# Attention steps and feed-forward steps in two loops in place of one interleaved loop

### What is the reference?

```python
# x: (8, 128, 256); queries, keys and values come from x1 = x + mixer(x)
scores = jnp.where(allowed, scores, -inf)           # 8 heads, 256 keys
p = jax.nn.softmax(scores)                          # Exp
o = (p @ v) @ Wo.T                                  # attention_out, 256 wide

def _bitlinear(x, w):                               # per token: max of |x|, round, matmul
    scale = 127.0 / max(max(abs(x)), EPS)
    return (round(x * scale) / scale) @ w_quant.T

h = gelu(_bitlinear(o, w1))                         # 256 -> 1024, exact gelu
x = x1 + _bitlinear(h, w2)                          # 1024 -> 256
```

### What was edited?

The loop of B + 3 steps becomes a loop of B + 1 attention steps and, behind it, a loop of B + 1 feed-forward steps, on TensorE, ScalarE and VectorE alike. In the second loop the hidden layer alternates between banks 1, 2 and 3, 4, and the transposed rounded hidden layer between banks 5 and 6. The evacuation of the latter goes from VectorE to ScalarE. Waits that tied the two halves are dropped, and the feed-forward waits now ask that all attention work on the bank is done.

```diff
             keys_out(0)
             keys_out(1)
             exps(0)
-            for n in range(B + 3):
+            for n in range(B + 1):
                 s = n % 2
-                if 0 <= n - 2 < B:
-                    act.wait_ge(s_xt, n - 1)
-                    if n >= 4:
-                        act.wait_ge(s_h, n - 3)
-                    nc.scalar.copy(xqT[:, s, :, :].rearrange("p k n -> p (k n)"),
-                                   bank[:, 7, 0:P].bitcast(BF16)).then_inc(s_xte, 1)
-                if 0 <= n - 1 < B:
+                if n:
...
-                if 0 <= n - 2 < B:
-                    if n >= 4:
-                        act.wait_ge(s_gq, 2 * n - 6)
-                    act.wait_ge(s_h, n - 1)
-                    nc.scalar.activation(hid[:, s, :], bank[:, 3:5, :].rearrange("p a n -> p (a n)"),
-                                         ACT.Gelu, scale=back[:, 0, n - 2:n - 1]).then_inc(s_gelu, 1)
                 if n + 1 < B:
                     exps(n + 1)
+
+            def ffn_rows(m):
+
+                act.wait_ge(s_xt, m + 1)
+                if m >= 2:
+                    act.wait_ge(s_h, m - 1)
+                nc.scalar.copy(xqT[:, m % 2, :, :].rearrange("p k n -> p (k n)"), bank[:, 7, 0:P].bitcast(BF16)).then_inc(s_xte, 1)
+
+            ffn_rows(0)
+            for m in range(B + 1):
+                if m + 1 < B:
+                    ffn_rows(m + 1)
+                if m < B:
+                    act.wait_ge(s_h, m + 1)
+                    if m >= 2:
+                        act.wait_ge(s_gq, 2 * m - 2)
+                    h0 = 1 + m % 2 * 2
+                    nc.scalar.activation(hid[:, m % 2, :], bank[:, h0:h0 + 2, :].rearrange("p a n -> p (a n)"),
+                                         ACT.Gelu, scale=back[:, 0, m:m + 1]).then_inc(s_gelu, 1)
+                if m:
+                    act.wait_ge(s_gt, m)
+                    if m >= 3:
+                        act.wait_ge(s_f, m - 2)
+                    nc.scalar.copy(gqT[:, 1 - m % 2, :], bank[:, 6 - m % 2, :].bitcast(BF16)).then_inc(s_gte, 1)
...
-            for n in range(B + 4):
+            for n in range(B + 1):
...
-                if 0 <= n - 4 < B:
-                    m = n - 4
-                    dve.wait_ge(s_f, m + 1)
-                    if m >= 2:
-                        dve.wait_ge(s_out[s], 16 * (m // 2))
-                    nc.vector.scalar_tensor_tensor(o_out[:, s, :], bank[:, 0, 0:DM], back[:, 1, m:m + 1], x1[:, m, :],
-                                                   ALU.mult, ALU.add).then_inc(s_fin, 1)
...
                     quantised(ao_sb[:, 1 - s, :], xq[:, n - 1, :], xr[:, 1 - s, :], 0, n - 1, s_xq)
-                if 0 <= n - 3 < B:
-                    m, t = n - 3, 1 - s
-                    dve.wait_ge(s_gt, m + 1)
+            for n in range(B + 1):
+                s = n % 2
+                if n < B:
+                    dve.wait_ge(s_gelu, n + 1)
+                    if n >= 2:
+                        dve.wait_ge(s_gt, n - 1)
+                    if n:
+                        dve.wait_ge(s_gq, 2 * n)
+                    quantised(hid[:, s, :], gq[:, s, :], gr, 1, n, s_gq)
+                if n:
+                    m, t = n - 1, 1 - s
+                    dve.wait_ge(s_f, m + 1)
                     if m >= 2:
-                        dve.wait_ge(s_f, m - 1)
-                    nc.vector.tensor_copy(gqT[:, t, :], bank[:, 6, :].bitcast(BF16)).then_inc(s_gte, 1)
-                if 0 <= n - 2 < B:
-                    dve.wait_ge(s_gelu, n - 1)
-                    if n >= 4:
-                        dve.wait_ge(s_gt, n - 3)
-                    if n >= 3:
-                        dve.wait_ge(s_gq, 2 * n - 4)
-                    quantised(hid[:, s, :], gq[:, s, :], gr, 1, n - 2, s_gq)
+                        dve.wait_ge(s_out[t], 16 * (m // 2))
+                    nc.vector.scalar_tensor_tensor(o_out[:, t, :], bank[:, 0, 0:DM], back[:, 1, m:m + 1], x1[:, m, :],
+                                                   ALU.mult, ALU.add).then_inc(s_fin, 1)
...
-                                if n >= 4 and g == 2:
-                                    pe.wait_ge(s_gelu, n - 3)
...
-                if n >= 3:
-                    pe.wait_ge(s_fin, n - 2)
...
-                pe.wait_ge(s_o, 2 * min(m + 2, B))
+                pe.wait_ge(s_aoe, B)
+                if m:
+                    pe.wait_ge(s_xte, m)
...
-                        if q == 1 and n >= 4:
-                            pe.wait_ge(s_gte, n - 3)
...
             def hidden(m):
 
                 pe.wait_ge(s_xte, m + 1)
-                pe.wait_ge(s_max, 8 * min(m + 4, B))
+                pe.wait_ge(s_max, 8 * B)
+                if m >= 2:
+                    pe.wait_ge(s_gelu, m - 1)
                 for c in range(2):
                     for k in range(KD):
-                        last = nc.tensor.matmul(bank[:, 3 + c, :], xqT[:, m % 2, k, :], w1q[:, k, c * 512:(c + 1) * 512],
+                        last = nc.tensor.matmul(bank[:, 1 + m % 2 * 2 + c, :], xqT[:, m % 2, k, :], w1q[:, k, c * 512:(c + 1) * 512],
                                                 start=k == 0, stop=k == KD - 1)
                 last.then_inc(s_h, 1)
 
             def rounded(m):
 
                 pe.wait_ge(s_gq, 2 * m + 2)
-                pe.wait_ge(s_pte, 4 * min(m + 4, B))
+                pe.wait_ge(s_pte, 4 * B)
+                if m >= 2:
+                    pe.wait_ge(s_gte, m - 1)
                 for c in range(FFT):
-                    last = nc.tensor.transpose(bank[:, 6, c * 64:(c + 1) * 64].bitcast(BF16),
+                    last = nc.tensor.transpose(bank[:, 5 + m % 2, c * 64:(c + 1) * 64].bitcast(BF16),
                                                gq[:, m % 2, c * P:(c + 1) * P], identb[:])
                 last.then_inc(s_gt, 1)
...
-                pe.wait_ge(s_klo, min(m + 6, B))
-                pe.wait_ge(s_ote, min(m + 3, B))
+                pe.wait_ge(s_klo, B)
+                pe.wait_ge(s_ote, B)
+                if m:
+                    pe.wait_ge(s_fin, m)
...
-            for n in range(B + 3):
+            for n in range(B + 1):
                 if n + 1 < B:
                     scores(n + 1)
-                if 0 <= n - 2 < B:
-                    ffn_input(n - 2)
-                if 0 <= n - 1 < B:
+                if n:
                     attended(n - 1)
                 if n < B:
                     probabilities(n, 0, 2)
                 if n + 2 < B:
                     keys(n + 2)
-                if 0 <= n - 1 < B:
+                if n:
                     attention_out(n - 1)
                 if n < B:
                     probabilities(n, 2, 4)
-                if 0 <= n - 2 < B:
-                    hidden(n - 2)
-                if 0 <= n - 3 < B:
-                    rounded(n - 3)
-                if n < B:
                     weighted(n)
-                if 0 <= n - 3 < B:
-                    ffn_output(n - 3)
+            ffn_input(0)
+            for m in range(B + 1):
+                if m + 1 < B:
+                    ffn_input(m + 1)
+                if m < B:
+                    hidden(m)
+                if m:
+                    rounded(m - 1)
+                    ffn_output(m - 1)
```

More of the change, by code:

```diff
@@ L1511, in attention_out @@
                 pe.wait_ge(s_ote, m + 1)
[L1512 to L1515, removed]
                 for k in range(KD):
```

### Where does the old version spend its time?

The page is one execution under the profiler, slowest core; times in us unless marked ns, Lnnn a source line. Parts: engine busy times, 40 slices in busy tenths (PEclk is TensorE's granted clock), DMA queues, the critical chain, the costliest instruction groups (busy, mean ns, idle before and its releaser), DMA issues.

```text
span 529.8 us, 9523 instructions
## 1 busy us (share of the span) xinstructions
PE 468.6 (88%) x3499; PEld 388.5 (73%) x3506; DVE 344.0 (65%) x672; ACT 243.3 (46%) x491; POOL 159.3 (30%) x147
## 2 busy tenths in 40 slices
PE   5899999799999999999999969589982389888875
PEld 2479888689798898988988858468760278777753
DVE  1886798874855867558475455066775366788665
ACT  0253433334434344334343342342642388999931
POOL 0685999400000000000000078875762740000000
PEclk9999999899999999999999979799986599899995
DMA  8366114141141321512300082000000110000000
GB/s 271 157 202 212 42 40 158 40 149 71 46 169 40 100 98 43 194 40 71 127 0 1 1 299 71 20 10 12 10 11 30 50 45 1 2 11 20 12 12 30
DMA packets 14619, 38.64 MB, mean 73 GB/s; under 512 B 2869, under 2 KB 6457, under 8 KB 14208
## 3 DMA queue, kind: packets, MB, share of 16 engines
q1 hardware_dynamic: 13184, 35.98, 19.4%
q0 software_dynamic: 1408, 2.33, 1.8%
HBM read 36.96 MB, written 2.23 MB: 74 GB/s over the span
## 4 chain that ended last, share of the span: by engine, by line
PE 61%; DVE 10%; ACT 10%; POOL 7%; issue 7%; DMA 3%; SPq 1%; DVEq 0%; POOLq 0%; ACTq 0%
PE bank L1295 6%; PE bank L1275 6%; PE bank L1277 5%; PE bank L1278 5%; PE bank L1343 5%; PE bank L1310 4%; POOL ysq L532 3%; ACT nwt L734 3%; PE bank L1376 3%; PE bank L1324 3%; PE bank L1323 3%; PE bank L1322 3%; PE bank L1311 3%; PE bank L1312 3%; PE bank L1334 2%
## 5 line engine op out<-in xcount | busy, mean ns | idle before, releaser
L532 POOL TENSOR_TENSOR ysq<-ysq 128x1024 f32<-128x1024 f32 (+2 forms) x24 | 35.0, 1460 | 214.4 <-ACT ysq L662 213.2
L888 DVE TENSOR_TENSOR_SCAN decay<-dec_b,con 128x1024 f32<-128x1024 f32 x32 | 73.4, 2338 | 0.8 <-DMA dec_b<-dec_scratch 0.8
L928 DVE TENSOR_TENSOR ysum<-bank,xd 128x512 f32<-128x512 f32 x32 | 22.1, 691 | 65.1 <-PE bank L1343 34.9
L599 ACT COPY bcT<-bank 128x512 f32<-128x512 f32 x64 | 37.5, 587 | 58.1 <-PE bank L1278 58.1
L1376 PE MATMUL bank<-woutT,y_T 128*128 128x257 f32 x256 | 64.0, 408 | 0.0
L1376 PEld LDWEIGHTS bank<-woutT,y_T 128*128 128x128 f32 x256 | 52.5, 208 | 10.7 <-issue 2.9
L1275 PE MATMUL bank<-h0hi,wbc_hi 128*128 128x512 f32 x128 | 52.1, 407 | 3.6 <-DVE wbc_lo L899 3.1
L629 ACT ACTIVATE sz<-bank 128x512 f32<-128x512 f32 x32 | 19.1, 598 | 77.8 <-PE bank L1312 68.5
L1277 PE MATMUL bank<-h0lo,wbc_hi 128*128 128x512 f32 x128 | 50.5, 394 | 0.0
L1278 PE MATMUL bank<-h0hi,wbc_lo 128*128 128x512 f32 x128 | 50.3, 393 | 0.0
L916 DVE TENSOR_TENSOR gT<-bank,decay 128x512 f32<-128x512 f32 x64 | 40.9, 683 | 13.2 <-PE bank L1295 12.8
(11 more groups left out here) (235 smaller groups left out, 1079.0 us busy)
## 6 DMA issues: line engine op xcount, KB each, us to landing
dec_b<-dec_scratch SPq DMA_DIRECT2D x32, 512.0 KB, 5.0
wbc<-in_wbc SPq DMA_DIRECT2D x8, 512.0 KB, 3.5
wxz<-in_wxz SPq DMA_DIRECT2D x8, 512.0 KB, 3.5
woutT<-in_woutT SPq DMA_DIRECT2D x1, 2080.0 KB, 11.4
x<-in_x SPq DMA_DIRECT2D x2, 512.0 KB, 5.1
kv_new<-in_w SPq DMA_DIRECT2D x1, 1024.0 KB, 8.0
w_in<-in_w SPq DMA_DIRECT2D x1, 1024.0 KB, 10.0
newkv_scratch<-kvrow SPq DMA_DIRECT2D x8, 128.0 KB, 1.7
```

Of the source, the lines that this page charges most:

```text
L888: nc.vector.tensor_tensor_scan(decay[:, h, :], dec_b[:, h, :], eye, 0.0, ALU.mult, ALU.add).then_inc(s_scan, 1)
```

### How long did it take before?

| | before |
|---|---|
| median of 3 runs | 536.47 us (533.27 to 536.97) |
| the profiled execution | 531.65 us, span 529.8 us |
| TensorE busy, whole span | 468.6 us (88%) |
| VectorE / ScalarE busy | 344.0 us (65%) / 243.3 us (46%) |
| matmuls that weight V with probabilities (L1548), 400 to 530 us | 256 of them, 49.7 us |
| ScalarE loads of a function table, 400 to 530 us | 12, 1283 ns each |
| Gelu on 128 x 1024 (L784) | 8, 1114 ns each |
| Exp of one head (L734) | 64, 498 ns each |

### Did it help?

The kernel now needs 2.2% more time.

The changed kernel takes 546.08 us (median of 4 runs, 544.99 to 550.43) against 535.63 us (median of 4 runs, 533.27 to 536.97) for the kernel before. By the medians it is 10.5 us slower, a ratio of 1.020. The ratios given with an interval are formed from all fast executions of both kernels, six of the changed one here: 1.0224, with a 95% interval of 1.0167 to 1.0281. The profiled execution of the changed kernel is its slowest, 550.43 us with a span of 548.6 us, so its trace shows about 4 us more than the median does. That of the kernel before is its fastest, 4 us under its median. So the two traces lie 18.8 us apart, where the medians lie 10.5 us apart.

The account below looks back on a forecast made before the run. ScalarE and TensorE together were taken as the bound. Attention to 490 us, first hidden-layer rounding near 501, seven feed-forward steps to 535, end near 541 against 529.8: 11 us more, so 547.5 us, between 540 and 558.

Parts of the forecast that it names:

- Attention steps keep their 8.9 us: Attention loop: all eight steps run at 8.9 us, about 62 us from first weighting of V (427.7 us) to last (490).
- Table loads of 2.6 us per interleaved step vanish: Interleaved steps of 11.80 us: the change removes their two ScalarE table loads of 1283 ns each.
- A feed-forward step of 4.2 to 4.5 us: Feed-forward loop: rounding, transposes, evacuation, second matmul, hidden matmul, Gelu and hand-overs take 8.4 to 9 us per two batches.
- No step under 3.8 us: Feed-forward loop on VectorE: rounding of 3.2 us and residual add of 0.5 more put a floor under each step.
- The opposite case: Whole kernel: attention steps shrink to TensorE's 7.7 us, feed-forward steps meet the 3.8 us floor; about 532 us.
- The passage between the loops: After attention: rounding, first hidden matmul, one table load and Gelu in series; first hidden-layer rounding starts near 501 us.
- A fall of the clock: A falling clock, 0.76 in the last stretch before, would add up to 7 us.

### Why was the prediction right?

The kernel was forecast to become 11 us slower, 547.5 us, and it became 10.5 us slower, 546.08 us.

The main cause is lost overlap. With all feed-forward work left out, the kernel takes 506.2 us. That work adds 27.7 us when its steps are interleaved with attention (533.9 us), and 39.9 us when it runs behind attention (546.1 us). The difference is 12.2 us and not 10.5, since the kernel before was 1.8 us faster beside these runs than in the first comparison. Interleaved, it used free time of engines: an attention step at full clock takes 8.9 us and leaves ScalarE 1.5 us and VectorE over 3 us idle, while a feed-forward step alone takes 4.13 us at full clock and fills no engine. The order of TensorE's queue in the new loop makes up about half of the loss, as told below.

Step by step:

- **Attention steps keep their 8.9 us.** This held at full clock: the trace after has steps of 8.85 us. The prediction put 62 us on the way from the first weighting of V to the last. With the feed-forward work left out, no step fell in clock and it took 60.8 us. The profiled execution of the changed kernel took 67 us, because two of the steps ran at a granted clock of 0.72 and took 12.0 us each.
- **Table loads of 2.6 us per interleaved step vanish.** This held, but their worth was underrated. The prediction called the kernel bound by ScalarE and TensorE together, and gave the loads no price of their own. With Identity in place of Gelu, which needs no change of table, the interleaved kernel fell by 11.0 us, to 522.9 us, and its full step from 11.8 to 10.27 us. ScalarE, busy 11.19 us of the step, had been the tighter limit, and TensorE stopped the gain at 10.2 us. The same edit to the split kernel gave 547.3 us, no gain. So the change gained about 11 us by uniting the Gelus and paid 24.5 us for the lost overlap (547.3 less 522.9 us). Their difference, 13.5 us, is a little above the net 10.5 us; each of these ratios is uncertain by 0.6%, about 3 us, and at a like granted clock (0.936 and 0.937) the spans of the two kernels with Identity were only 17.6 us apart. The Trainium skill, page "ScalarE: Activation LUTs", section "Table sets: the hidden batching unit", has the rule to batch activation calls by set rather than by function. By that rule the changed kernel, with one load in place of 11, should win. The loads did cost 11.0 of the 14.1 us that they last, but reordering the program around them cost more. The same page of the Trainium skill, section "What ACT_TABLE_LOAD costs", gives about 1283 ns for a load and a drain of about 1380 ns with it. The loads of this trace take 1283 ns too. The drain does not show: a load starts 0.02 us behind the end of the Gelu in front of it (471.97 and 471.99), and Gelu starts 0.02 us behind a load's end (469.56 plus 1.28, start 470.86). So here the measured cost of a switch is 1.3 us.
- **A feed-forward step of 4.2 to 4.5 us, set by a loop of waits over two batches that passes through the rounding.** The size was nearly right (4.13 us at full clock, 4.4 us as the mean of the seven steps) and the loop was the wrong one. The trace has a loop of one step, without the rounding: ScalarE's copy 1.01, second matmul 1.05, hidden matmul 0.88, Gelu 1.11. It is made by the order of two queues. With the hidden matmul issued ahead of the second one, the step fell to 3.5 us and the kernel to 540.6 us. That the forecast of the size came out is in part luck, as it was added up from another path.
- **No step under 3.8 us.** This was wrong. With the order changed, VectorE went round in 3.48 to 3.53 us. From the start of a rounding to the start of the residual add are 3.08 us, and from there to the next rounding 0.40 us (514.94, 518.02 and 518.42 us in that trace), as the add starts 0.08 us before the rounding has ended, and the next rounding 0.08 us before the add has. The prediction had 3.2 and 0.5 us, and rounded their sum up. The opposite case built on that floor, 532 us, doesn't come out of its own terms either: they take 11 to 15 us off 547.5, which is 533 to 536 us.
- **The passage between the loops.** The first rounding was forecast 11 us behind the last weighting of V and came 13.5 us behind it, with TensorE at a granted clock of 0.62 in that stretch. With single banks it took 12.0 us, and with the copy back on VectorE as well 11.0 us. A fall of the clock was allowed for, with up to 7 us. The forecast also put the one table load left between the hidden matmul and Gelu. It ran beside the matmul:

```profile
506.32 1.49 PE L1529 MATMUL bank<-w1q,y_T 128*128 128x512 bf16 x3 [0.22 <-issue]
...
506.53 1.28 ACT L793 ACT_TABLE_LOAD   x1
...
507.85 1.11 ACT L793 ACTIVATE y_T<-bank,back 128x1024 f32<-128x1024 f32 x1
```

From the start of the last attention output's copy to the first rounding are 4.70 us here, and 4.71 us with Identity and no load, so that term was worth nothing.

A lower clock is the smaller part of the difference at most. In six executions of the kernel after, the spans were 547.9 and 548.6 us at a mean granted clock of 0.926 and 0.928, and 543.2 and 544.6 us at 0.943, so a hundredth of the clock goes with about 3 us. The kernel before was mostly at 0.94 to 0.95, so some 3 us may be the clock's; whether the split itself lowers it was not tested. But where both kernels were at 0.937 to 0.943, the kernel before had spans of 529.8 to 536.0 us and the kernel after 543.2 to 544.6 us, at least 7 us apart. Neither are the doubled banks or the copy moved to ScalarE the cause: with both undone the split kernel took 549.3 us, 1.029 times the kernel before.

### What carries over to other kernels?

An interleaved step is priced by what it adds to the step of its host, not by its own length: here 2.9 us with two table loads in it, and 1.4 us without, against 4.13 us alone. Before a program is reordered to save a cost of one engine, the wall time of both loops should be laid out with their idle time, as the save is bounded by the next engine's busy time (with the table loads gone, TensorE was busy 10.2 us of a 10.3 us step here). Where a loop runs by itself and no engine is full, look at the order in each queue before adding buffers: doubled banks alone changed nothing that could be measured, and one matmul moved ahead of another, with the banks doubled, gave 5.5 us.

### What did the runs show of the hardware that was not expected?

TensorE's granted clock fell inside attention steps in which it had hardly been idle: in the profile after, 458.1 to 470.1 us has TensorE busy 11.3 of 12.0 us with a granted clock of 0.72, and the steps just before and behind it, with the same work, have 1.00 and take 8.9 and 8.8 us. The levels within it are 2.4 and 1.2 GHz (weighting V took 4.93 us there, 3.79 us in a step at full clock). In the other such step the clock is 0.50, the lower level, from about 440 to 446.6 us, and TensorE had been busy without a gap since 438 us. The traces of six further kernels have one such step in three and none in three, one of the three being the interleaved loop with Identity. Why it fell there is open; nothing was run on it. It moves a single execution by about 3 us a time, which is enough for the 5 us over which this kernel's runs spread; that it is their cause was not checked, as one execution of each kernel has a trace.
